# Attention and expert block: X normalised in place, router logits from the attention product, most weight transposes behind the last attention

### What does this kernel compute?

```python
x = x + _layernorm(attn(_layernorm(x), Wq, Wk, Wv, Wo))    # x: 4 x 1024 x 256, f32
x = x + _layernorm(ffn(_layernorm(x), norm_w, gate_w, gate_b, w1, b1, w2, b2))

def attn(x, Wq, Wk, Wv, Wo):          # over channels: 256 x 256 scores per batch
    q, k, v = x @ Wq, x @ Wk, x @ Wv
    scores = q.T @ k / sqrt(8)
    return (softmax(scores) @ v.T).T @ Wo

def ffn(x, ...):                      # 16 experts, top 4, H = I = 256
    t = x * rsqrt(mean(x*x) + 1e-5) * norm_w
    logits = t @ gate_w.T + gate_b
    G = softmax over the top 4 logits, else 0
    h = w1[e] @ t + b1[e]; a = min(h[::2], 7); b = clip(h[1::2], -7, 7)
    y = w2[e] @ (a * sigmoid(1.702 * a) * (b + 1)) + b2[e]
    return x + sum_e G[e] * y
```

### What was edited?

X is normalised in place by `norm_of`, its mean, reciprocal deviation and deviation are kept, and the last stage multiplies X by the deviation and adds the mean again. `wos` gets 16 more columns, the centred Wo times the gate weights; a small product beside each of the two products of the mixer carries them on, so that `route` holds the gate weights and the mixer's gate columns. The logits are then one product of the transposed normalised x with `route`, scaled and added on VectorE. The rows that are staged are x times `u_rstd`, without a tile for u; `stage` has two sides instead of one. Of the 48 weight parts 4 are done in each batch and 32 behind the last attention, with three raw slots instead of two. GpSimd's scatters run in order of batch. The loop over the middle batches is unrolled. The writing of the pads and all of the expert stage keep their instructions.

```diff
+    SLOTS = 3
+    EARLY = 4
-    FILLS = 3 * (E // B)
+    FILLS = 3 * E
...
+            def load_expert(e):
+                r = slot_of(e)
+                wait(sp, w_low, 3 * (e - SLOTS + 1))
...
+            for b in range(B):
+                for j in range(TB):
+                    scatter(b, j)
...
+            def mix(b):          # TensorE
+                turn(b, 0) if b else None
+                pe.wait_ge(gram_copied, b + 1)
+                wait(pe, routes_read, b)
+                square(halves(5), gram, wks).then_inc(prod_done, 1)
+                if b:
+                    ranks_of(b - 1)
+                    turn(b, 1)
+                else:
+                    turn_wos()
+                pe.wait_ge(prod_copied, 2 * b + 1)
+                square(halves(4), wqs, prod).then_inc(scores_done, 1)
+                if b == 0:
+                    gate_of_wos()
+                    turn(b, 0)
+                    turn(b, 1)
+                for t in range(2, TB // 2):
+                    turn(b, t)
+                for n in range(2):
+                    turn_weights(EARLY * b + n)
                 pe.wait_ge(probs_ready, b + 1)
+                square(halves(5), probs, wos).then_inc(prod_done, 1)
+                pe.wait_ge(wos_gate_copied, 1)
+                wait(pe, x_added, TB * b)
+                square(gate_halves(prod_gate_sums), probs, wos, slice(D, D + E)).then_inc(prod_gate_done, 1)
                 pe.wait_ge(prod_copied, 2 * b + 2)
+                square(halves(4), wvT, prod).then_inc(mixer_done, 1)
+                pe.wait_ge(prod_gate_copied, b + 1)
+                square(gate_halves(mixer_gate), wvT, prod_gate, slice(0, E)).then_inc(mixer_gate_done, 1)
+                for n in range(2, EARLY):
+                    turn_weights(EARLY * b + n)
...
+                for j in range(TB):          # TensorE, attend
+                    for c in range(C):
+                        last = pe.matmul(routes[:, j, :], xnT[:, c, j * P:(j + 1) * P], route[:, c, :],
+                                         start=(c == 0), stop=(c == C - 1))
+                last.then_inc(routed, 1)
...
+            gram_of(0)
+            set_up()
+            pe.wait_ge(attn_w_loaded, 32)
+            mix(0)
+            for b in range(B - 1):
+                attend(b)
+                gram_of(b + 1)
+                mix(b + 1)
+            attend(B - 1)
+            for n in range(2):
+                turn_weights(EARLY * B + n)
+            ranks_of(B - 1)
+            for n in range(EARLY * B + 2, FILLS):
+                turn_weights(n)
...
+            def routing(b):          # VectorE
+                attention_added(b)
+                routes_added(b)
+                mark_tokens(b)
+                u_variance(b)
+                choose(b)
+                gates_of(b)
+                mark_gates(b)
...
+            for b in range(B - 1):
+                norm_of(b + 1)
+                routing(b)
+                places_of(b)
+                softmax_max(b + 1)
+                for j in range(3):
+                    low_rows(b, j)
+                softmax_scale(b + 1)
+                for n in range(2):
+                    low_weights(EARLY * (b + 1) + n)
+                for j in range(3, TB):
+                    low_rows(b, j)
+                if b + 2 < B:
+                    norm_stats(b + 2)
+                for n in range(2, EARLY):
+                    low_weights(EARLY * (b + 1) + n)
+            routing(B - 1)
+            low_weights(EARLY * B)
+            low_weights(EARLY * B + 1)
+            places_of(B - 1)
+            low_rows(B - 1, 0)
+            low_rows(B - 1, 1)
+            for j in range(2, TB):
+                low_weights(EARLY * B + j)
+                low_rows(B - 1, j)
+            for n in range(EARLY * B + TB, FILLS):
+                low_weights(n)
```

More of the change, by code:

```diff
@@ L329, in apart, with slot_of, batch @@
             engine.sem_inc(wait_over, 1)
+        def slot_of(e):
+            return (e + SLOTS - 1) % SLOTS
+        def batch(b):
+            return slice(b * TB, (b + 1) * TB)
         def sends_of(c):
@@ L340, in _, with load_x @@
         def _(sp):
-            for b in range(B):
+            def load_x(b):
                 for n in range(2):
-                    wait(sp, x_loaded[n], 16 * b)
                     half = slice(n * TB // 2 * D, (n + 1) * TB // 2 * D)
                     sp.dma_start(X[:, b * TB * D:(b + 1) * TB * D][:, half],
[L347 to L356, removed]
@@ L359, in _ @@
-            sp.wait_ge(setup_done, 1)
[L361 to L368, removed]
@@ L373, in _ @@
+            sp.dma_start(gate_b_all[:], gate_b.partition_broadcast(P)).then_inc(setup_loaded, 16)
+            load_x(1)
+            load_expert(0)
+            for b in range(2, B):
+                load_x(b)
+            sp.wait_ge(setup_done, 1)
+            for e in range(1, SLOTS):
+                load_expert(e)
             sp.wait_ge(zeros_ready, 1)
@@ L376, in _ @@
                              zero_rows[:, 0:D].unsqueeze(1).to_broadcast([P, N // P, D])).then_inc(sums_zeroed, 16)
-            with sp.Fori(1, E // 2) as k:
-                for r in range(2):
-                    load_expert(k * 2 + r, r)
+            for e in range(SLOTS, E):
+                load_expert(e)
             sp.wait_ge(w_low, 3 * E)
@@ L396, in _ @@
             sp.wait_ge(pads_written, 16 * (E + 1))
-            for j in range(TB):
-                sp.wait_ge(rows_sent[j], 16 * TOP * B)
+            for side in range(2):
+                for j in range(TB):
+                    sp.wait_ge(rows_sent[side][j], 16 * TOP * len(range(side, B, 2)))
             def load_tile(m, c):
@@ L498, in scatter @@
                         rows, bass.IndirectOffsetOnAxis(ap=row_i[:, side, j * TOP + k:j * TOP + k + 1], axis=0),
[L499 to L516, removed]
+                        stage[:, side, j, :], None).then_inc(rows_sent[side][j], 16)
+            for b in range(B):
+                for j in range(TB):
+                    scatter(b, j)
             pool.wait_ge(step_biases_done, 1)
@@ L706, in _, with mix @@
-            gram_out(0)
-            for t in range(TB // 2):
-                turned_out(0, t)
-            power_of_x(1, 2)
-            prod_out(1)
-            exp_scores(0)
-            prod_out(2)
-            mixer_out(0)
-            front(0, 0, last_batch=False)
-            with act.Fori(0, (B - 2) // 2) as k:
-                front(2 * k + 1, 1)
-                front(2 * k + 2, 0)
-            front(B - 1, (B - 1) % 2, next_batch=False)
+            def mix(b, meanwhile):
+                gram_out(b)
+                meanwhile(0)
+                if b:
+                    turned_out(b, 0)
+                prod_out(2 * b + 1)
+                meanwhile(1)
+                if b:
+                    turned_out(b, 1)
+                meanwhile(2)
+                exp_scores(b)
+                for t in range(2 if b else 0, TB // 2):
+                    turned_out(b, t)
+                high_weights(EARLY * b)
+                high_weights(EARLY * b + 1)
+                prod_out(2 * b + 2)
+                prod_gate_out(b)
+                mixer_out(b)
+                mixer_gate_out(b)
+                meanwhile(3)
+                high_weights(EARLY * b + 2)
+                high_weights(EARLY * b + 3)
@@ new lines, in gate_exp, with attended @@
+            def gate_exp(b):
+                act.wait_ge(gate_in_ready, b + 1)
+                act.activation(gate_e[:], gate_e[:], ACT.Exp).then_inc(gate_exp_done, 1)
+            def attended(b):
+                for j in range(TB):
+                    square(b, j)
+                act.wait_ge(squared, 2 * TB * b + TB)
+                log_of(3 * b + (3 if b < B - 1 else 2), squares[:, 0, :], 1.0 / D, 0)
+                power(rstd[:]).then_inc(att_rstd_ready, 1)
+                for j in range(TB):
+                    square(b, TB + j)
+                act.wait_ge(u_var_ready, b + 1)
+                log_of(3 * b + (4 if b < B - 1 else 3), u_var[:, batch(b)])
+                power(u_rstd[:, batch(b)]).then_inc(u_rstd_ready, 1)
@@ new lines, in _, with rows_of @@
+            act.wait_ge(consts, 1)
+            x_scales(0)
+            mix(0, set_up)
+            for b in range(B - 1):
+                x_scales(b + 1)
+                attended(b)
+                for j in range(3):
+                    high_rows(b, j)
+                gate_exp(b)
+                def rows_of(place):
+                    if place in (1, 2):
+                        high_rows(b, 2 + place)
+                    if place == 3:
+                        for j in range(5, TB):
+                            high_rows(b, j)
+                mix(b + 1, rows_of)
@@ L837, in square, with gate_halves, gram_of @@
                                          start=(c == 0), stop=(c == C - 1))
                 return last
-            def gram_of(b, side):
```

(147 more changed lines are left out.)

465 lines of the change are left out of this document (163 added, 302 removed).

### What does the profiler show before the change?

The page is one execution under the profiler, slowest core; times in us unless marked ns, Lnnn a source line. Parts: engine busy times, 40 slices in busy tenths (PEclk is TensorE's granted clock), DMA queues, the critical chain, the costliest instruction groups (busy, mean ns, idle before and its releaser), DMA issues.

```text
span 663.3 us, 15523 instructions
## 1 busy us (share of the span) xinstructions
PE 526.1 (79%) x3923; PEld 452.9 (68%) x3924; DVE 478.4 (72%) x1265; ACT 323.6 (49%) x710; POOL 412.4 (62%) x337
## 2 busy tenths in 40 slices
PE   0888788778774640099999999999999999982874
PEld 0777667667663520088888888888888888871643
DVE  5236836945945660179999999999999999983685
ACT  1246446447435240034555555555555555555584
POOL 1000065565664677418888888888888788885743
PEclk9999879869866555589999999999999999996898
DMA  6992163463363357549998999989989989922795
GB/s 227 319 366 56 47 203 128 147 202 120 132 212 123 119 202 281 176 84 132 121 122 118 131 135 138 130 123 132 126 123 130 128 121 128 125 32 50 236 289 186
DMA packets 167525, 101.20 MB, mean 153 GB/s; under 512 B 118945, under 2 KB 153137, under 8 KB 167489
## 3 DMA queue, kind: packets, MB, share of 16 engines
q1 hardware_dynamic: 138592, 65.06, 41.8%
q0 software_dynamic: 28896, 35.70, 28.5%
HBM read 26.57 MB, written 57.18 MB: 126 GB/s over the span
## 4 chain that ended last, share of the span: by engine, by line
PE 63%; DVE 12%; issue 7%; DMA 6%; POOL 5%; ACT 5%; SPq 2%; ACTq 0%; DVEq 0%; POOLq 0%
PE bank L1001 31%; PE bank L1014 15%; PE bank L879 5%; POOL expert_rows L497 4%; PE bank L836 3%; DVE W L1229 2%; ACT square_out L652 2%; DMA W<-result_sums 2%; DMA raw<-in_L_ffn_w 2%; PE bank L900 2%; PE bank L939 1%; PE bank L1064 1%; PE bank L845 1%; PE bank L1062 1%; ACT area L567 1%
## 5 line engine op out<-in xcount | busy, mean ns | idle before, releaser
L531 POOL DMA_INDIRECT result_sums<-area,marks x158 | 260.9, 1651 | 71.4 <-issue 41.0
L1001 PE MATMUL bank<-area,W 128*128 128x256 f16 x1896 | 222.2, 275 | 36.0 <-DMA area<-expert_rows 35.9
L1001 PEld LDWEIGHTS bank<-area,W 128*128 x1896 | 186.7, 99 | 59.2 <-issue 36.5
L497 POOL DMA_INDIRECT expert_rows<-stage,row_i x128 | 124.8, 975 | 147.2 <-DVE stage L1217 114.3
L1361 DVE TENSOR_SCALAR area<-bank,bias_ring 128x256 f32<-128x256 f32 x316 | 137.7, 477 | 16.8 <-PE bank L1001 8.4
L1014 PE MATMUL bank<-W,area 128*128 x948 | 116.5, 273 | 1.3 <-ACT area L742 1.3
L1014 PEld LDWEIGHTS bank<-W,area 128*128 128x128 f16 x948 | 92.5, 98 | 12.7 <-issue 2.0
L742 ACT ACTIVATE area<-bank,marks 128x256 f32<-128x256 f32 x158 | 74.0, 472 | 42.9 <-PE bank L1014 41.8
L567 ACT ACTIVATE area<-area 128x512 f16<-128x512 f32 x79 | 49.8, 630 | 73.3 <-DVE area L1381 73.3
L732 ACT ACTIVATE area<-area 128x512 f32<-128x512 f32 x79 | 49.8, 630 | 60.1 <-DVE area L1361 59.3
L939 PE MATMUL bank<-ident,raw 128*128 128x128 f32 x192 | 40.0, 365 | 26.7 <-DVE W L1229 17.7
(11 more groups left out here) (158 smaller groups left out, 577.7 us busy)
## 6 DMA issues: line engine op xcount, KB each, us to landing
raw<-in_L_ffn_w SPq DMA_DIRECT2D x32, 256.0 KB, 3.3
result_sums<-zero_rows SPq DMA_DIRECT2D x2, 4096.0 KB, 21.4
W<-result_sums SPq DMA_DIRECT2D x32, 256.0 KB, 5.0
expert_rows<-zero_rows SPq DMA_DIRECT2D x17, 288.0 KB, 2.8
X<-in_L_attn_x SPq DMA_DIRECT2D x8, 512.0 KB, 5.1
raw<-in_L_ffn_w SPq DMA_DIRECT2D x32, 128.0 KB, 3.5
out<-W SPq DMA_DIRECT2D x8, 512.0 KB, 3.6
result_sums<-area,marks POOLq DMA_INDIRECT x158
```

Source lines behind the costliest of these rows:

```text
L497: pool.indirect_dma_start(rows, bass.IndirectOffsetOnAxis(ap=row_i[:, side, j * TOP + k:j * TOP + k + 1], axis=0), stage[:, j, :], None).t ...
L531: pool.indirect_dma_start(sums[c % 2], bass.IndirectOffsetOnAxis(ap=marks[:, c, h, 0:1].bitcast(U32), axis=0), y_t[:, c % RESULTS, h, :], ...
L1001: last = pe.matmul(to, of, uT2[:, c % DATA, 2 * u_part + h, :], start=(n == 1), stop=(n == 3 * C))
```

### How fast was the old version?

| | |
|---|---|
| profiled execution | 665.03 us, span 663.3 us |
| busy share of the span: PE, DVE, ACT, POOL | 79%, 72%, 49%, 62% |
| PE busy and granted clock, 40.0 to 91.5 us | 42.0 us, 0.87 |
| PE busy and granted clock, 143.0 to 194.5 us | 41.4 us, 0.83 |
| PE busy and granted clock, 240.0 to 263.5 us | 2.4 us, 0.50 |
| first matmul of the expert stage (L1001) | 281.29 us |
| ScalarE copy of one weight part (L638), mean | 683 ns (w1), 592 ns (w2) |
| last low weight part (L1229) | 238.79 us, 0.69 us |
| scatters (L497) | 128, median 0.960 us of GpSimd, first at 81.7 us |
| logit products (L900), four batches | 19.1 us |

### What did the forecast say?

The pads, waiting for the last low weight part, were taken to bound the start of the expert stage; of 29 to 40 us saved in front about 17 us reach it, so 670.4 - 17 gives 653 us, 8 times in 10 between 641 and 666 us.

### What happened to the run time?

Run time went down by 4.7%.

The change makes the kernel faster: 630.46 us median (629.23 to 633.31, four runs) against 667.26 us (659.60 to 671.84, four runs) of the kernel before, a ratio of 0.9532 with a 95% interval of 0.9452 to 0.9611. The ratio is that of the fast runs alone, without the two slow ones of the kernel before (670.41 and 671.84 us), and so it stands for a gain of 31 us where the medians give 36.8 us.

The account below looks back on a forecast made before the run.

Parts of the forecast that it names:

- What sets the start of the expert stage: Before the expert stage: pads waiting for the last low weight part end last, near 264 us; scatters, ending near 236 us, do not.
- The sum from the last part to the first expert matmul: Sync queue before the expert stage: 228 + 1.6 + 28.8 + 4.2 + 3.8 = 266 us, from the last low weight part on.
- A batch of 41 us: Batch cycle before the expert stage: the chain from attention to softmax, products and copies takes near 41 us, where it was 51.2 us.
- The top four and places: Inside each batch, after the second root: choosing the top four and their places takes 12 us.
- The first attention: Start of the batches: 40 us, to which three batches of 41 us add up to the last attention near 163 us.
- The postponed parts at 1.33 us each: Behind the ranks of the last batch, at about 188 us: 30 weight parts at 1.33 us each, done near 228 us.
- Pads faster without the scatters: Pads on the sync queue: with fewer scatters beside them they may run a few us faster, 264 us instead of 266 us.

### Why was the prediction right in its mechanism and wrong in its size?

The prediction said 653 us, with a range of 641 to 666 us; the kernel took 630.46 us. The direction and what ends last were right, and the gain was put at about half its size. The forecast was 670.4 us, the median known then, less 17 us. The profiled execution before took 665.0 us, 5.4 us less than that median; the first expert matmul, forecast at 264 us, came at 245.8 us, 18.2 us sooner; and the stages behind it took 3.7 us more. Together they lead from 653.4 us to the 633.3 us of the profiled execution of the changed kernel.

**What sets the start of the expert stage: right.** It was forecast that the scatters would fall out of the path, and that the pads, waiting for the last low weight part, would end last, with the first expert matmul about 38 us behind that part. The last scatter is issued at 223.6 us, the pads are issued until 236.5 us, and the first matmul comes at 245.8 us, 39.0 us behind the last part. With the pads written between the last weight loads instead, the kernel took 619.4 us against 630.5 us, although the last part itself came 12.1 us later. It came later because the weight loads were issued later: the sync queue had to issue the pads between them and took 6.1 us for a round of four loads and two pads, where four loads had gone out every 4.0 us. The Trainium skill, "Trainium Kernel Development and Optimization", section Key Constraints, says that DMAs of the different queues run on the same 16 engines and interleave. The trace of that run agrees: with the pads beside weight loads and scatters the engines were 0.99 busy from 180 to 200 us, where they had been 0.93 busy, and a weight load landed 4.3 us after its issue in the median, where it had been 3.7 us. Whether the queue or the engines would have set the 6.1 us alone is not shown.

The sum from the last part to the first expert matmul came out right partly by luck. The prediction had 1.6 us to the first pad, 28.8 us of pads, 4.2 us for the load of b2 and 3.8 us for the first tile, 38.4 us. Measured were 1.7, 28.0, 3.7 and 5.4 us, and 0.2 us between pads and b2, 39.0 us: what the last term lacked, the pads and b2 nearly gave back.

**A batch of 41 us: the step that failed.** The terms of the prediction were attention with squares and root 9.5, X added 4, second root 2.5, top four and places 12, softmax with products and copies 11. They add up to 39 us and were rounded up to 41. Measured from the third attention to the fourth of the changed kernel: 9.5, 3.2, 2.2, 9.9 and 11.3, in all 36.1 us; the mean of the three batches is 35.3 us. The top four and places were too large by 2.1 us, X added by 0.8 us, the second root by 0.3 us, the last term too small by 0.3 us, and 2 us were in no term. Over three batches 41 against 35.3 us is 17 us. The first attention was put at 40 us and came at 36.4 us. Together they make the whole miss at the last attention, forecast at 163 us and seen at 142.4 us.

**The postponed parts at 1.33 us each: right.** From the 19th low part (167.9 us) to the 48th (done at 206.8 us) it is 38.9 us for 30 parts, 1.30 us each, at a granted clock of 0.50, which is the lower of TensorE's two levels (1.2 GHz). The last part was forecast 65 us behind the last attention and came 64.4 us behind it.

**Pads faster without the scatters: 2 us forecast, 0.8 us measured.** The 17 pads took 28.0 us with seven of them behind the last scatter, and 28.8 us before the change with all beside scatters. In the changed kernel's chain of waits a pad follows the other in 1.66 us beside the scatters (212.10 to 213.76 us) as behind them (227.60 to 229.27 us).

**The last stage: not foreseen.** From the first load of the results to the end of the span, the three profiled kernels with the old front take 53.2 to 54.2 us, and three with the new one 57.8 to 58.6 us. Since X is kept normalised, the last step multiplies it by its deviation, 0.66 us a tile on VectorE where the plain addition took 0.60 us. The groups by line of that stage, before the change and after it:

```profile
L1420 DVE TENSOR_TENSOR W<-W,X 128x256 f32<-128x256 f32 x32 | 17.4, 598 | 0.9 <-ACT W L790 0.7
```

```profile
L1475 DVE SCALAR_TENSOR_TENSOR W<-X,x_std,W 128x256 f32<-128x256 f32 x32 | 19.4, 664 | 2.6 <-DVE mv L1485 1.5 <-ACT W L821 1.0
```

That is 2.0 us of busy time of the 4 us; that the rest comes from the same step is argued, not shown.

**The main cause.** The expert stage starts 35.5 us sooner (245.8 instead of 281.3 us), and 32.7 us of that is the last weight part, done at 206.8 instead of 239.5 us. It is done sooner because the router's choice no longer goes through normalising, transposing and multiplying u, and because the batches, freed of most weight parts, follow each other every 35 us instead of every 50 us. With the rewritten front alone and the parts spread over the batches the kernel took 644.3 us, 23 us less than before; there the last attention starts at 183.5 us and the last part ends 34.2 us behind it, against 192.3 and 47.2 us before. The first step of the top four comes 14.5 us behind the last attention instead of 29.3 us. With 32 of the 48 parts postponed instead, the time was 630.5 us, 14 us less though timed on another occasion, and the expert stage started 12.6 us sooner. In the old front the postponed parts add nothing of the kind: with two slots for loaded weights the kernel took 676.3 us against 666.9 us before the change, with three 662.1 us against 665.6 us. And they need the third slot: the changed kernel with two slots, and with its first expert loaded later, took 641.4 us. Which part of the rewriting (logits by gate columns, the second staging side, the order of the engines' work) gives how much of the 23 us was not taken apart. With the parts spread, the last low part comes 21.8 us sooner than before; 13.0 us of it lie in the last batch, 4.6 us in the earlier first attention and 4.2 us in the three batches between.

### What carries over to other kernels?

When work is moved off a repeated chain to a place behind it, look for what waits for its last piece: here 17 pads and a small load, 32 us of a queue's time, stood behind the last weight part, and most of the pads could go in between. They are not free there: they share a queue and the DMA engines with the weight loads, whose round grew from 4.0 to 6.1 us. A chain is costed from its own durations, term by term, and its sum is left as it is; a margin added to one round comes back once for each round. And a run of postponed work needs enough buffers to cover its load: at three parts in 4 us and a load of 3.6 us, two slots made TensorE wait up to 3.5 us for a load, while with three no load is among the larger waits of its matmuls.

### What was not expected of the hardware?

The pads of 288 KB kept their pitch of 1.66 us whether scatters ran beside them or not, so it was not the traffic that set it. With the scatters over, from 227 to 236.5 us, the DMA engines were 0.52 busy. The chain of waits holds nothing there but the sync queue's own steps: it reads the row number of a pad (0.28 and 0.16 us), issues the write (0.55 us), and starts the next after short gaps, 1.66 us in all. So the queue's own work sets the pitch there. The scatters kept theirs too: 32 in the 40 us from 75 to 115 us at a DMA share of 0.42, and 16 in 20 us at 0.99, with the pads early. What gave way with the pads early was the weight path, whose last part came 12.1 us later, with the sync queue and the DMA engines both full. The Trainium skill, "DMA: Bandwidth & Descriptors", section Anatomy of one DMA — SWDGE (gpsimd) path, gives 2.0 us and the bytes over 436 GB/s for a DMA from GpSimd; by that an estimate for a scatter of 128 rows of 1,152 bytes is 2.3 us. The shortest scatter of the changed kernel landed in 2.4 us and the median in 2.5 us, which agrees; in the stretch of late weight loads, 165 to 226 us, the median was 3.5 us.
